# A ranking tower on one core: transposes by 64 samples through the product ring, dense layers per tile, new orders

## The chip, the core and the metric

The kernel runs on one NeuronCore of a Trainium2 chip. TensorE (PE) multiplies matrices into PSUM, VectorE (DVE) and ScalarE (ACT) work on PSUM and SBUF, GpSimd (POOL) here only issues gathers, and SyncE (SP) issues the other transfers. Each engine has its own queue and runs it in order; semaphores tie them together. The metric is device time in microseconds (us), less is better.

## What is computed

For 1024 samples, 32 embedding rows of 64 numbers are gathered, one per table. Each pair of features i < j has a 64x64 matrix of its own, and gives one number per sample. With the 32 row sums and 16 dense inputs this makes 544 inputs of a three-layer network.

```python
e = jnp.stack([tbl_0[ids[:, 0]], ..., tbl_31[ids[:, 31]]], axis=1)
z = jnp.sum(x, axis=-1)
outer = jnp.einsum('bpd,pde,bpe->bp', xi, kernels, xj)      # 496 pairs
h = jnp.concatenate([z, outer, dense_ctx], axis=1)
h = jnp.maximum(h @ W_top1 + b_top1, 0.0)                   # 544 -> 512
h = jnp.maximum(h @ W_top2 + b_top2, 0.0)                   # 512 -> 256
y = h @ W_top3
```

Everything is float32.

## The kernel before

The samples are cut into 8 tiles of 128 (`ROWS`). Two features side by side are a duo; there are 16. POOL gathers the rows of a tile into `x` (samples on partitions), the highest feature first, 32 gathers a tile, three tiles deep (L299 to L309). PE transposes x duo by duo, so that `xt` has features on partitions; four duos are a batch, written to the PSUM tile `bank` and copied to `xt` by ACT (L589).

The 496 pairs are cut into 31 units of 16 pairs (`UNITS`, L52). For each unit PE makes `y`, x times the pair matrices, in one of three PSUM slots of two banks (`Y_SLOTS`); then DVE multiplies it with the other feature. There are two kinds:

- Summed units (19): samples stand on partitions, "upright" or, for the last one, "within". PE makes `y` at L350 with `xt` as weights. DVE multiplies with `x` into `prod` (L546, L538; five slots, `R_SLOTS`), and the sums over 64 columns are shared: DVE reduces the first pairs at once (L506), ACT the other 8 or 9 one by one (L573). They come out in `h_in`, samples on partitions.
- Across units (12): pairs stand on partitions. PE makes `y` at L338 with the matrices as weights, DVE multiplies with `xt` into `prod_t` (L525; six slots), and PE sums over partitions by products with `picks` into `acc`: `fold` (L370), once for two units. `fold_z` (L381) adds the 32 row sums. ACT copies `acc` to `hin_t` (L626).

When a tile's sums are done, PE transposes `h_in` (the part "h", L411) through `bank`, and ACT copies it to `hin_t` (L593, L595). The dense layers run for two tiles at once, as products 256 columns wide, through `bank`: `l1` four times (L389, relu at L578), `l2` twice (L397, L600), `l3` (L404, L604). A table written by hand, `parts_of` (L129), says ahead of which unit each fold, transpose and layer stands on PE. ACT empties the bank two units ahead of its sums (`EVACUATED_AHEAD`). Tiles 2 and 4 hold the four `l1`, tiles 3 and 5 `l2` and `l3`, tile 6 all seven; tile 7 holds tile 6's alone ("s1", "s2", "s3"), and tile 7's own layers come at the end, at L471 and behind it.

PE's order is the table's; DVE multiplies unit u, then reduces unit u - 1 (L554). DVE and PE wait for each other through `y_ready` and `prod_done`: `y` of a unit waits until the unit three before is multiplied (L330). Units 0, 1, 7 and 16 are the first that need another batch of x (`FIRST_UNIT`). The pair matrices come in seven transfers of SP, some held back behind gathers (`K_CHUNK_AFTER`). The result leaves in four transfers of 256 values.

## Time and profile before

| | |
|---|---|
| Median of 3 runs | 463.11 us (461.73 to 463.71) |
| The profiled execution | 463.78 us, its span 462.0 us |
| Busy in the span | PE 397.7 us (86%), DVE 372.4 (81%), ACT 359.1 (78%), POOL 242.4 (52%) |
| Granted TensorE clock, mean | 0.978 |
| DMA | 19.33 MB, 42 GB/s on average; a gather lands 2.5 us after its issue (median) |
| A copy of a batch of x by ACT (L589) | 0.58 us for 512 columns, 32 times |
| Weight loads on PE | 269.1 us (58%), beside the products |

A matmul in float32 is recorded as two instructions, so that "x16" is eight products. In the lists of instructions a product is followed by what it writes and reads, `y<-xt,k_sb`, the number of partitions and columns written by one, and how many stand in a row. "64*128" in a row of the trace is the part of the array used: 64 rows, 128 columns.

A timeline row is start, duration from the first start to the last end, engine, line, instruction and count; in brackets is how long the engine sat idle before it, and who ended that. A row of the chain is start, duration, and who held the end at that time. Products are pipelined, so the time that one group takes of PE is the distance from its start to the next group's.

### The profile page before, as it was taken

The numbers are of one execution on the slowest core, as the hardware profiler recorded it, in microseconds if no ns is written. First come the engines' busy times: TensorE is split into PE (matmuls) and PEld (weight loads), VectorE is DVE, ScalarE is ACT, GpSimd is POOL, SyncE is SP. The second block draws the span as 40 slices with busy tenths as digits, with TensorE's granted clock in tenths as the row PEclk, the third lists the DMA queues.
The fourth block names the chain that finished last, engine by engine and source line by source line (L and its number), as shares of the span: only waits on it lengthen the run. The fifth ranks groups of instructions, "written<-read, shape, count | busy, mean of one in ns | idle before, by whom it ended". The sixth has DMA issues, their size and how long they took to land.

```text
span 462.0 us, 11759 instructions
## 1 busy us (share of the span) xinstructions
PE 397.7 (86%) x3920; PEld 269.1 (58%) x3920; DVE 372.4 (81%) x460; ACT 359.1 (78%) x2748; POOL 242.4 (52%) x262
## 2 busy tenths in 40 slices
PE   0276799898989999899989999999989999899882
PEld 0164445664467666665666666665666667676462
DVE  0145889999987988899888988899897877879940
ACT  1044879979995889879995889879995789958980
POOL 5777777777777777777777775777100000000000
PEclk9998999999989999999989999999999999999997
DMA  5687111111111111112411111113200000000000
GB/s 184 233 312 243 27 29 27 28 28 30 28 29 27 29 27 28 28 31 24 33 26 30 27 28 22 29 29 24 13 3 2 2 0 4 0 2 2 2 1 2
DMA packets 13261, 19.33 MB, mean 42 GB/s; under 512 B 7952, under 2 KB 7952, under 8 KB 12432
## 3 DMA queue, kind: packets, MB, share of 16 engines
q0 software_dynamic: 8192, 8.40, 11.3%
q1 hardware_dynamic: 5008, 10.17, 6.3%
q8 instruction: 31, 0.51, 0.5%
q14 instruction: 30, 0.25, 0.2%
HBM read 18.55 MB, written 0.00 MB: 40 GB/s over the span
## 4 chain that ended last, share of the span: by engine, by line
PE 54%; ACT 17%; DVE 12%; issue 9%; POOL 5%; DMA 2%; DVEq 0%
PE y L350 18%; ACT prod L573 15%; PE y L338 11%; PE acc L370 8%; PE bank L389 7%; DVE prod L546 5%; POOL x L306 5%; DVE prod_t L525 4%; PE bank L397 3%; PE bank L319 3%; DVE h_in L506 3%; PE acc L381 1%; DMA x<-in_tbl_dram,ids_sb 1%; ACT xt L589 1%; DMA ids_sb<-in_ids_dram 1%
## 5 line engine op out<-in xcount | busy, mean ns | idle before, releaser
L573 ACT ACTIVATE prod<-prod 128x64 f32<-128x64 f32 x1328 | 318.3, 243 | 43.3 <-DVE prod L546 40.9
L306 POOL DMA_INDIRECT x<-in_tbl_dram,ids_sb x256 | 241.7, 944 | 82.5 <-issue 77.1
L573 ACT ACTIVATION_READ_ACCUMULATOR prod<-prod 128x1 f32 x1328 | 251.2, 189 | 0.1
L546 DVE TENSOR_TENSOR prod<-y,x 128x1024 f32<-128x1024 f32 (+2 forms) x192 | 175.5, 951 | 47.6 <-PE y L350 35.9
L350 PE MATMUL y<-k_sb,xt 64*128 64x512 f32 (+4 forms) x1024 | 173.0, 461 | 12.3 <-DVE prod L546 5.0
L525 DVE TENSOR_TENSOR prod_t<-y,xt 128x1024 f32<-128x1024 f32 x96 | 116.8, 1217 | 13.6 <-PE y L338 13.4
L338 PEld LDWEIGHTS y<-xt,k_sb 64*128 64x128 f32 x1536 | 99.9, 194 | 43.9 <-issue 18.5
L350 PEld LDWEIGHTS y<-k_sb,xt 64*128 64x128 f32 x1024 | 80.1, 192 | 61.5 <-issue 27.2
L338 PE MATMUL y<-xt,k_sb 64*128 64x128 f32 x1536 | 107.6, 283 | 9.6 <-DVE prod L546 7.2
L506 DVE TENSOR_REDUCE h_in<-prod 128x7 f32<-128x448 f32 (+1 forms) x152 | 94.7, 628 | 0.0
L370 PE MATMUL acc<-prod_t,picks 128*32 128x256 f32 x768 | 47.4, 386 | 0.0
L319 PE MATMUL bank<-ident,x 128*128 128x128 f32 x128 | 22.5, 302 | 26.6 <-DMA x<-in_tbl_dram,ids_sb 23.9
L589 ACT ACTIVATE xt<-bank 128x512 f32<-128x512 f32 x32 | 18.7, 584 | 27.1 <-PE bank L319 27.0
L319 PEld LDWEIGHTS bank<-ident,x 128*128 128x128 f32 x128 | 14.5, 150 | 39.6 <-issue 32.3
L389 PE MATMUL bank<-hin_t,w 128*128 128x256 f32 (+1 forms) x160 | 34.1, 362 | 0.0
L370 PEld LDWEIGHTS acc<-prod_t,picks 128*32 128x32 f32 x768 | 22.9, 111 | 17.5 <-issue 3.5
L389 PEld LDWEIGHTS bank<-hin_t,w 128*128 128x128 f32 x160 | 26.4, 190 | 5.6 <-issue 1.5
L578 ACT ACTIVATE h_t<-bank,bias 128x256 f32<-128x256 f32 (+1 forms) x16 | 6.9, 446 | 16.1 <-PE bank L389 16.1
L538 DVE TENSOR_TENSOR prod<-y,x 128x512 f32<-128x512 f32 x16 | 10.3, 687 | 10.7 <-PE y L350 10.7
L397 PE MATMUL bank<-h_t,w 128*128 128x256 f32 (+1 forms) x80 | 16.0, 347 | 0.7 <-ACT h_t L578 0.7
L397 PEld LDWEIGHTS bank<-h_t,w 128*128 128x128 f32 x80 | 12.3, 190 | 4.0 <-issue 2.3
L381 PE MATMUL acc<-xt,picks 128*32 128x256 f32 x128 | 8.7, 379 | 0.0
(33 smaller groups left out, 47.7 us busy)
## 6 DMA issues: line engine op xcount, KB each, us to landing
x<-in_tbl_dram,ids_sb POOLq DMA_INDIRECT x256, 2.5
k_sb<-in_L_rec_kernels_dram SPq DMA_DIRECT2D x2, 1024.0 KB, 5.7
k_sb<-in_L_rec_kernels_dram SPq DMA_DIRECT2D x1, 2048.0 KB, 7.8
k_sb<-in_L_rec_kernels_dram SPq DMA_DIRECT2D x1, 1792.0 KB, 12.4
k_sb<-in_L_rec_kernels_dram SPq DMA_DIRECT2D x1, 1280.0 KB, 8.1
w<-in_W_top_dram SPq DMA_DIRECT2D x1, 1280.0 KB
k_sb<-in_L_rec_kernels_dram SPq DMA_DIRECT2D x1, 512.0 KB, 4.2
w<-in_W_top_dram SPq DMA_DIRECT2D x1, 512.0 KB
```

Of the source, the lines that this page charges most:

```text
L306: nc.gpsimd.indirect_dma_start(x[:, t % X_SLOTS, f * DIM:(f + 1) * DIM], None, tables[f], bass.IndirectOffsetOnAxis(ap=ids_sb[:, t, f:f + ...
L319: last = nc.tensor.transpose(bank[:, n * ROWS:(n + 1) * ROWS], x[:, t % X_SLOTS, a * ROWS:(a + 1) * ROWS], ident[:, :])
L338: last = nc.tensor.matmul(dst[:, side * SIDE_COLS + m * ROWS:side * SIDE_COLS + (m + 1) * ROWS], k_sb[half, u * SIDE_COLS + m * ROWS:u * S ...
L350: last = nc.tensor.matmul(dst[:, side * SIDE_COLS + place * DIM:side * SIDE_COLS + (place + count) * DIM], xt[half, t % 2, c, :], k_sb[hal ...
L370: last = nc.tensor.matmul(acc[32 * quad:32 * quad + 32, 0:2 * ROWS], pick(2 * g + half), prod_t[:, slot, at:at + 2 * ROWS], start=g == 0 a ...
L389: last = nc.tensor.matmul(dst, w1[:, b, n * 128:(n + 1) * 128], hin_t[:, b, k * ROWS:(k + wide) * ROWS], start=b == 0, stop=b == BLOCKS - 1)
L397: last = nc.tensor.matmul(dst, w2[:, j, n * 128:(n + 1) * 128], h1_t[:, j, k * ROWS:(k + wide) * ROWS], start=j == 0, stop=j == H1 // 128 - 1)
L506: nc.vector.tensor_reduce(h_in[:, t % 2, r * UNIT_PAIRS:r * UNIT_PAIRS + mine], prod[:, unit % R_SLOTS, 0:mine * DIM].rearrange("b (p e) - ...
L525: done = nc.vector.tensor_tensor(prod_t[:, v % T_SLOTS, :].rearrange("p (n b) -> p n b", b=ROWS), y[unit % Y_SLOTS][:, :].rearrange("p (n ...
L546: done = nc.vector.tensor_tensor(made[:, :, cols], from_y[:, :, cols], both.to_broadcast([128, 2, count * DIM]), ALU.mult)
L573: done = nc.scalar.activation(cols, cols, ACT.Copy, accum_out=h_in[:, t % 2, at:at + 1])
L589: done = nc.scalar.activation(xt[:, t % 2, a:a + BATCH_DUOS, :].rearrange("p a b -> p (a b)"), bank[:, :], ACT.Copy)
```

## The change

1. x and h are transposed by 64 samples: each piece is turned in two halves, rows 0 to 63 and 64 to 127, which go to the two banks of a slot of `y`. So turns take a place in one ring (`RING`) with the units' `y`, and no longer use `bank`. A turn of x is 2 duos in tile 0, 4 in tiles 1 and 2, 8 behind (`turn_duos`). ACT copies a turn at once (L704, L710, L711).
2. 14 units are across and 17 summed. Which square of features is which is a list (`SUMMED_SQUARES`), and units of tile 0 are sorted by the lowest duo they need. From tile 1 on summed (S) and across (T) units are mixed by `KINDS`, with "within" as the 14th summed one. The unit at place p of tile t is `ORDERS[t][p]`.
3. ACT sums as many pairs per unit as `ACT_PAIRS` says, 138 a tile (137 in tile 0), and DVE 134.
4. Dense layers run per tile, 128 columns wide, one tile behind. `b_top1` is a row of `w1`, met by a row of ones. `l3` writes one row, and each tile's result leaves in a transfer of 128 values in one row.
5. Places of folds, turns and layers, and how far ahead ACT empties them, are new tables. At the end relus are shared by ACT and DVE, and `l2` goes piece by piece behind them.

```diff
+SUMMED_SQUARES = [(11, 12), (10, 12), (7, 8), (6, 8), (5, 8), (4, 8), (3, 4), (2, 4), (1, 4), (0, 4)]
+def square(a, c):
+    return upright((a, c, 4)) if (a, c) in SUMMED_SQUARES else across(a, c)
...
+KINDS = "STTSSSTTSTTSSSTTTSTTSSTSSSTSTSS"
+WITHIN_AT = 13
+def mixed(kinds, within_at):
+    summed = [u for u in SUMMED if UNITS[u] != WITHIN]
+    summed.insert(within_at, UNITS.index(WITHIN))
+    left = {"S": iter(summed), "T": iter(ACROSS)}
+    return [next(left[kind]) for kind in kinds]
...
+ORDERS = [list(range(UPT))] + [mixed(KINDS, WITHIN_AT)] * (TILES - 1)
...
+def lowest_duo(u):
+    kind, what = UNITS[u]
+    return 0 if kind == "within" else min(what) if kind == "across" else min(run[0] for run in what)
+def turn_duos(t):
+    return GATHER_DUOS if t == 0 else 4 if t < 3 else 8
+def turn_waited_for(t, p):
+    return (DUOS - 1 - min(lowest_duo(u) for u in ORDERS[t][:p + 1])) // turn_duos(t)
...
-K_CHUNK_AFTER = {3: 0, 5: 1}
+K_CHUNK_AFTER = {2: 0, 3: 1, 5: 3}
...
-ACT_PAIRS_OF_TILE = 166
-ACT_PAIRS = [(r + 1) * ACT_PAIRS_OF_TILE // SPT - r * ACT_PAIRS_OF_TILE // SPT for r in range(SPT)]
-EVACUATED_AHEAD = 2
...
+FIRST_ACT_PAIRS = [4, 4, 9, 5, 12, 8, 11, 9, 7, 7, 7, 10, 9, 12, 7, 6, 10]
+ACT_PAIRS = [14, 4, 8, 6, 4, 9, 5, 11, 8, 8, 8, 9, 9, 14, 7, 7, 7]
+EVACUATED_AHEAD = {'x': 3, 'h': 3, 'l1': 4, 'l2': 3, 'l3': 1, 'fold': 2}
+FIRST_FOLDS = ((16, 3), (27, 3), (30, 1))
+FOLDS = ((15, 3), (27, 3), (30, 1))
+Z_WITH = 2
+MLP_AT = {'h': 5, 'l1a': 8, 'l1b': 11, 'l2': 21, 'l3': 22}
+X_AT = {1: (-4, 1, 5, 14), 2: (-2, -3, 1, 13), 3: (-1, 2)}
...
-        for r, u in ((1, 1), (2, 7), (3, 16)):
-            parts[u].append(("x", 0, r))
+        for r in range(DUOS // turn_duos(t)):
+            parts[min(p for p in range(UPT) if turn_waited_for(t, p) >= r)].append(("x", 0, r))
     else:
-        parts[4].append(("h", t - 1))
-        parts[5].append(("x", t, 2))
-        parts[13].append(("x", t, 3))
-    for n, u in enumerate((9, 18, 30)):
-        parts[u] += [("fold", t, 2 * n), ("fold", t, 2 * n + 1)]
...
+        for r, p in enumerate(X_AT[min(t, 3)]):
+            if p >= 0:
+                parts[p].append(("x", t, r))
+        parts[MLP_AT["h"]].append(("h", t - 1))
     if t < LAST:
-        parts[26].append(("x", t + 1, 0))
-        parts[30].append(("x", t + 1, 1))
-    m = t // 2 - 1
...
+RING = [entry for t in range(TILES) for p in range(UPT)
+        for entry in [part for part in PARTS[t][p] if part[0] in ("x", "h")] + [("y", t, p)]]
...
-            gathers_in(sp, 0, 2)
...
-                if t >= 3 and t % 2:
-                    m = t // 2 - 1
-                    sp.wait_ge(bank_drained, filled(("l3", m)))
-                    sp.dma_start(out_v[m], y_out[:, :], allow_slow_non_contiguous=True).then_inc(out_done, 16)
-            sp.wait_ge(bank_drained, filled(("s3", 1)))
-            sp.dma_start(out_v[LAST // 2], y_out[:, :], allow_slow_non_contiguous=True).then_inc(out_done, 16)
-            sp.wait_ge(out_done, 16 * (TILES // 2))
+            for t in range(TILES):
+                sp.wait_ge(bank_drained, filled(("l3", t)))
+                sp.dma_start(out_v[t:t + 1, :], y_out[:, t * ROWS:(t + 1) * ROWS]).then_inc(out_done, 16)
+            sp.wait_ge(out_done, 16 * TILES)
...
-            def transpose_x(t, r):
-                gathers_in(pe, t, r)
-                for n in range(BATCH_DUOS):
-                    a = DUOS - BATCH_DUOS * (r + 1) + n
-                    last = nc.tensor.transpose(bank[:, n * ROWS:(n + 1) * ROWS],
-                                               x[:, t % X_SLOTS, a * ROWS:(a + 1) * ROWS], ident[:, :])
-                return last
...
+            def slot_free(entry):
...
+                at = RING.index(entry) - Y_SLOTS
+                if at >= 0:
+                    before = RING[at]
+                    if before[0] == "y":
+                        pe.wait_ge(prod_done, before[1] * UPT + before[2] + 1)
+                    else:
+                        pe.wait_ge(turned_out, turned(before))
+            def turn(entry):
+                kind, t = entry[0], entry[1]
+                if kind == "x":
+                    duos = turn_duos(t)
+                    first = DUOS - duos * (entry[2] + 1)
+                    for batch in range(entry[2] * duos // GATHER_DUOS, (entry[2] + 1) * duos // GATHER_DUOS):
+                        gathers_in(pe, t, batch)
+                    pieces = [x[:, t % X_SLOTS, a * ROWS:(a + 1) * ROWS] for a in range(first, first + duos)]
+                else:
+                    pe.wait_ge(dve_summed, (t + 1) * SPT)
+                    pe.wait_ge(act_summed, (t + 1) * SPT)
+                    pe.wait_ge(dense_in[t % 2], (t // 2 + 1) * 16)
+                    pieces = [h_in[:, t % 2, b * 128:min((b + 1) * 128, SUM_COLS)] for b in range(SUM_BLOCKS)]
+                slot_free(entry)
+                for n, piece in enumerate(pieces):
+                    for k in range(2):
+                        rows = slice(k * TURN_COLS, (k + 1) * TURN_COLS)
+                        at = k * SIDE_COLS + n * TURN_COLS
+                        last = nc.tensor.transpose(slot(entry)[0:piece.shape[1], at:at + TURN_COLS], piece[rows, :],
+                                                   ident[rows, rows])
+                last.then_inc(turned_in, 1)
...
-                wait(pe, prod_done, unit + 1 - Y_SLOTS)
-                dst = y[unit % Y_SLOTS]
+                slot_free(("y", t, p))
+                dst = slot(("y", t, p))
...
                 for b in blocks:
-                    last = nc.tensor.matmul(dst, w1[:, b, n * 128:(n + 1) * 128],
-                                            hin_t[:, b, k * ROWS:(k + wide) * ROWS],
+                    last = nc.tensor.matmul(dst, w1[:, b, n * 128:(n + 1) * 128], hin_t[:, b, :],
                                             start=b == 0, stop=b == BLOCKS - 1)
...
+                if kind == "l1":
+                    if part[2] == 0:
+                        wait(pe, bank_drained, filled(("l1", t, 1)) - 1)
+                        pe.wait_ge(acc_drained, t + 1)
+                        pe.wait_ge(turned_out, turned(("h", t)))
+                    for n in (2 * part[2], 2 * part[2] + 1):
+                        last = layer1(bank[:, n * ROWS:(n + 1) * ROWS], n, range(BLOCKS))
...
+            pe.wait_ge(prod_done, units)
+            for j in range(4):
+                if j % 2:
+                    pe.wait_ge(dve_cut, j // 2 + 1)
+                else:
+                    pe.wait_ge(act_cut, j // 2 + 1)
+                for n in range(H2 // 128):
+                    last = layer2(tail_l2[n], n, (j,))
+            last.then_inc(tail_filled, 1)
+            pe.wait_ge(act_cut, 3)
+            pe.wait_ge(dve_cut, 3)
```

On PE, between tiles 3 and 4 of the kernel before: the last folds and z of a tile, a batch of x, "within" (the 128x64 rows), then units 0 to 3 and the transposes of the sums (L411).

```order
L370 MATMUL acc<-prod_t,picks 32x256 x16
L381 MATMUL acc<-xt,picks 32x256 x8
L319 MATMUL bank<-ident,x 128x128 x4
L350 MATMUL y<-k_sb,xt 128x64 x16
L350 MATMUL y<-k_sb,xt 128x384 x2
L350 MATMUL y<-k_sb,xt 128x128 x2
L338 MATMUL y<-xt,k_sb 128x128 x8
L350 MATMUL y<-k_sb,xt 128x384 x2
L350 MATMUL y<-k_sb,xt 128x128 x2
L338 MATMUL y<-xt,k_sb 128x128 x8
L411 MATMUL bank<-ident,h_in 128x128 x2
L411 MATMUL bank<-ident,h_in 64x128
```

The same place now, from tile 3 on: a turn of 8 duos (L430), z (L492), the last fold (L481), the tile's last unit, the next tile's places 0 and 1, the second turn, places 2 to 4, and the turn of the sums.

```order
L430 MATMUL y<-ident,x 128x64 x16
L492 MATMUL acc<-xt,picks 32x256 x8
L481 MATMUL acc<-prod_t,picks 32x256 x8
L461 MATMUL y<-k_sb,xt 128x512 x2
L461 MATMUL y<-k_sb,xt 128x384 x2
L461 MATMUL y<-k_sb,xt 128x128 x2
L449 MATMUL y<-xt,k_sb 128x128 x8
L430 MATMUL y<-ident,x 128x64 x16
L449 MATMUL y<-xt,k_sb 128x128 x8
L461 MATMUL y<-k_sb,xt 128x512 x4
L430 MATMUL y<-ident,h_in 128x64 x4
L430 MATMUL y<-ident,h_in 32x64 x2
```

The two batches that stood on the bank are turns in the ring of `y`, twice as large, and "within" has gone from this place.

On ACT, around the same end of a tile before: sums (L573), the copy of `acc`, a batch of x, and the copies of the transposed sums.

```order
L573 ACTIVATE prod,h_in<-prod 128x64 x26
L626 ACTIVATE hin_t<-acc 128x2x128
L589 ACTIVATE xt<-bank 128x512
L573 ACTIVATE prod,h_in<-prod 128x64 x35
L593 ACTIVATE hin_t<-bank 128x2x128
L595 ACTIVATE hin_t<-bank 64x128
L573 ACTIVATE prod,h_in<-prod 128x64 x9
L589 ACTIVATE xt<-bank 128x512
```

And now, with the sums at L691, the copies of turns at L704, that of `acc` at L737, and the relu of `l1` at L720:

```order
L691 ACTIVATE prod,h_in<-prod 128x64 x40
L704 ACTIVATE xt<-y 128x1024
L691 ACTIVATE prod,h_in<-prod 128x64 x7
L737 ACTIVATE hin_t<-acc 128x256
L691 ACTIVATE prod,h_in<-prod 128x64 x7
L704 ACTIVATE xt<-y 128x1024
L691 ACTIVATE prod,h_in<-prod 128x64 x21
L710 ACTIVATE hin_t<-y 128x256
L711 ACTIVATE hin_t<-y 32x128
L691 ACTIVATE prod,h_in<-prod 128x64 x18
L720 ACTIVATE h_t<-bank 128x512
```

Before the copies of h stand 35 sums behind the last copy of x there, and now 21; the copies of x are of 1024 columns, and the relu of `l1` is one of 512.

On PE at the start before: batches of four duos, and the first units that need them.

```order
L319 MATMUL bank<-ident,x 128x128 x4
L350 MATMUL y<-k_sb,xt 128x384 x2
L350 MATMUL y<-k_sb,xt 128x128 x2
L319 MATMUL bank<-ident,x 128x128 x4
L338 MATMUL y<-xt,k_sb 128x128 x8
L350 MATMUL y<-k_sb,xt 128x384 x2
L350 MATMUL y<-k_sb,xt 128x128 x2
```

And now:

```order
L430 MATMUL y<-ident,x 128x64 x8
L461 MATMUL y<-k_sb,xt 128x384 x2
L461 MATMUL y<-k_sb,xt 128x128 x2
L430 MATMUL y<-ident,x 128x64 x4
L461 MATMUL y<-k_sb,xt 128x512 x4
L430 MATMUL y<-ident,x 128x64 x4
L461 MATMUL y<-k_sb,xt 128x256 x4
L449 MATMUL y<-xt,k_sb 128x128 x8
L461 MATMUL y<-k_sb,xt 128x384 x2
```

The second batch stood ahead of all units but the first; now turns of two duos (x4) stand ahead of the first unit that needs each.

## Rows read from the trace of the kernel before

**Rows 1.** Busy time by stage, seven tiles, their sum and mean.

```profile
sum 362.00, PE 339.99 PEld 229.44 DVE 325.36 ACT 311.53 POOL 184.59; mean PE 48.57 PEld 32.78 DVE 46.48 ACT 44.50 POOL 26.37
```

**Rows 2.** One line, the copy of `acc`: count, ns min/median/max, first and last start.

```profile
L626 ACT ACTIVATE hin_t<-acc x8: 357/383/383, 79.0 to 440.9; 128x256 f32<-128x256 f32 x8
```

**Rows 3.** The chain that ended last, in tile 4: start, us, what.

```profile
237.31 0.87 PE bank L411 x3
...
281.92 0.60 PE bank L319 x4
...
283.14 5.05 ACT prod L573 x43
```

**Rows 4.** The same chain in tile 3, by line.

```profile
by line: ACT prod L573 49.6%; PE y L350 11.5%; PE y L338 10.9%; PE bank L397 7.5%; issue 4.6%; PE acc L370 3.6%; DVE prod L546 3.3%; PE bank L319 2.4%; DVE prod_t L525 2.3%; ACT xt L589 1.8%; DVE h_in L506 1.4%; ACT hin_t L593 0.5%; ACT hin
```

**Rows 5.** Timeline of PE in tile 4.

```profile
242.94 2.43 PE L389 MATMUL bank<-hin_t,w 128*128 128x256 f32 x10
245.30 1.13 PE L350 MATMUL y<-k_sb,xt 64*128 64x512 f32 x4
...
247.25 1.93 PE L370 MATMUL acc<-prod_t,picks 128*32 128x256 f32 x32
249.11 1.13 PE L350 MATMUL y<-k_sb,xt 64*128 64x512 f32 x4
250.07 1.06 PE L338 MATMUL y<-xt,k_sb 64*128 64x128 f32 x16
250.96 1.03 PE L350 MATMUL y<-k_sb,xt 64*128 64x512 f32 x4
251.82 1.06 PE L338 MATMUL y<-xt,k_sb 64*128 64x128 f32 x16
252.81 0.66 PE L319 MATMUL bank<-ident,x 128*128 128x128 f32 x4
253.40 1.13 PE L350 MATMUL y<-k_sb,xt 64*128 64x512 f32 x4
```

**Rows 6.** Timeline of DVE in tile 4, two rows behind idle time.

```profile
246.63 1.23 DVE L546 TENSOR_TENSOR prod<-y,x 128x1024 f32<-128x1024 f32 x1 [1.58 <-ACT h_t L578]
...
284.48 1.29 DVE L538 TENSOR_TENSOR prod<-y,x 128x512 f32<-128x512 f32 x2 [1.31 <-PE y L350]
```

**Rows 7.** Groups by line and form: busy us, mean ns of one, idle before.

```profile
L573 ACT ACTIVATE prod<-prod 128x64 f32<-128x64 f32 x1328 | 318.3, 243 | 43.3 <-DVE prod L546 40.9 <-issue 1.8
...
L338 PEld LDWEIGHTS y<-xt,k_sb 64*128 64x128 f32 x1536 | 99.9, 194 | 43.9 <-issue 18.5 <-DVE prod L546 15.7 <-DVE prod_t L525 8.1
...
L506 DVE TENSOR_REDUCE h_in<-prod 128x7 f32<-128x448 f32 x112 | 67.6, 610 | 0.0
...
L506 DVE TENSOR_REDUCE h_in<-prod 128x8 f32<-128x512 f32 x40 | 27.1, 677 | 0.0
```

**Rows 8.** Timeline of the start: POOL, PE and DVE.

```profile
4.95 0.94 POOL L306 DMA_INDIRECT x<-in_tbl_dram,ids_sb  x1 [0.30 <-issue]
...
24.89 1.09 PE L319 MATMUL bank<-ident,x 128*128 128x128 f32 x4 [5.96 <-DMA x<-in_tbl_dram,ids_sb]
...
37.88 0.64 PE L319 MATMUL bank<-ident,x 128*128 128x128 f32 x4 [2.86 <-DMA x<-in_tbl_dram,ids_sb]
...
41.37 1.22 DVE L546 TENSOR_TENSOR prod<-y,x 128x1024 f32<-128x1024 f32 x1 [3.43 <-PE y L350]
```

**Rows 9.** Timeline of the end: DVE, PE and ACT.

```profile
444.01 1.14 DVE L506 TENSOR_REDUCE h_in<-prod 128x7 f32<-128x448 f32 x2
...
448.08 0.27 PE L411 MATMUL y<-ident,h_in 128*64 128x128 f32 x1
...
449.50 0.88 ACT L578 ACTIVATE h_t<-y,bias 128x128 f32<-128x128 f32 x3
...
450.52 2.02 PE L397 MATMUL bank<-h_t,w 128*128 128x128 f32 x16 [0.65 <-ACT h_t L578]
```

**Rows 10.** Waits of SP's queue: us in total, times, longest.

```profile
SPq L184 <- DMA out_dram<-y_out: 7.1, 1, 7.1
```

442 lines of the change are left out of this document (226 added, 216 removed).

## The prediction

> **What bounds the kernel now.** I read first how long a tile takes. The copy of the transposed-product sums out of `acc` (L626) comes once per tile; from its first to its last start lie seven tiles [rows 2], (440.9 - 79.0) / 7 = 51.7 us each. So the profiled execution of 463.8 us (span 462.0) is a start of 79.0 us, seven tiles of 51.7, 21.1 us behind them, and 1.8 us outside the span. Next, the load of each engine in those tiles [rows 1]: PE 48.6 us, DVE 46.5, ACT 44.5. No engine fills 51.7, and the three are within 4 us of each other, so the chain must say who holds whom. In tile 4 (234 to 286 us) it runs over PE alone from the transpose of the sums at 237.3 to the transpose of x at 282.5, 45 us, and then over ScalarE's row sums (5.05 us in one piece) [rows 3]. In tile 3 ScalarE's row sums are 49.6% of the chain [rows 4]. So even tiles, which hold the four wide `l1` products, are PE's; odd tiles are ScalarE's, above all where rows of summed units follow each other (units 24 to 30 and 0, 2, 4). VectorE is never the holder for long, but starves when PE does something other than `y`: 1.6 us behind an `l1` product, 1.3 us before "within" [rows 6].
>
> **PE's work per tile, by starts in its stream** [rows 5]. An upright unit takes 0.86 us (250.96 to 251.82), across 0.89 (from 250.07), two folds 1.86 (0.93 each), four transposes 0.59 (252.81 to 253.40), one `l1` part of ten records 2.36 (242.94 to 245.30). Whatever leaves the 64-row form costs 0.1 us going (across 0.99 from 251.82, in place of 0.89) and 0.1 coming back (upright 0.96 from 249.11, in place of 0.86). Before: 30 units at 0.9 and "within" at 1.9 (28.9), six folds (5.6), z and visits (1.5), four batches of x at 0.75 (3.1), h about 1.0, dense layers (4 x 2.5 with their visits and some 4.9 for `l2` and `l3`, over two tiles: 7.4). Sum 47.5.
>
> - **Transposes by 64 samples.** 16 duos become 32 half transposes, still 16 pairs on the two row halves. The trace has no such instruction. The nearest row is an across unit: 16 records on alternating row halves, 64 rows by 128 columns, each behind its own weight load, take 0.89 us, 0.11 per pair of records [rows 5]. The weight load of 194 ns [rows 7] is thus passed twice as often as its length allows, so halves do overlap. I take 16 x 0.11 = 1.8 us, and no change of form: 3.1 becomes 1.8, and h 1.0 becomes 0.4: **-1.9 us**. The other bound is no overlap: 32 x 0.148 (0.59 / 4) = 4.7 us, +1.6 for x, about +1 in all. The Trainium skill (TensorE: Matmul & The Clock Gate, section "LDWEIGHTS (loading the stationary operand)") speaks against the cut: a weight load takes as long for few rows as for 128, since its time goes by columns. By that alone 32 loads of 107 ns, an estimate from its formula, would be 3.4 us, more than the 3.1 us now. The trace does not contradict that for one load, but loads for the two row halves run side by side in it, at 0.11 us per pair [rows 5].
> - **14 units across, not 12:** one more group of folds, **+0.95 us**. The product itself costs the same (0.86 against 0.89).
> - **Dense layers per tile:** `l1` is 40 records of 128 columns and `l2` 16, at 0.126 (2.02 / 16 [rows 9]) 7.1 us, with `l3` and four visits 7.8 against 7.4: **+0.3**. But each tile has the same, where before even tiles had 10 us and odd ones 4.9.
>
> PE: 47.5 - 1.9 + 0.95 + 0.3 = 46.9 us.
>
> **VectorE and ScalarE.** A reduce costs 0.610 for 7 pairs and 0.677 for 8 [rows 7]: 0.067 per pair and 0.14 fixed. 19 reduces with 138 pairs become 17 with 134: -0.5 us. Two multiplies change kind at the same price. DVE: 46.5 becomes 46.0. ScalarE sums 166 pairs a tile now, 138 then (the new list), at 0.240 each (318.3 / 1328 [rows 7]): -6.7 us. Copies stay about equal (0.58 for 512 columns by the table of the profile, one of 1024 about 1.0 as an estimate in place of two). ACT: 44.5 becomes 38.
>
> **The period.** ScalarE drops out as a holder: with summed and across units mixed, its longest stretch (positions 20 to 30, 69 pairs, 16.6 us) lies beside 17.5 us of VectorE's work. PE (46.9) and VectorE (46.0) remain, joined by three `y` slots, and now three turns per tile stand in these slots, each until ScalarE has copied it. With three units queued VectorE has 3.4 to 5.3 us of work (1.13 across, since the 1.23 of a record [rows 6] overlaps the next start by 0.1, and 1.78 with a reduce). The bursts on PE are 2.4 us before positions 8 and 11, 2.9 before 15 and 27, and 2.9 to 3.0 with a slot gone before 30. I expect VectorE to starve some 0.5 us at 11, 1 us at 28 to 30, 0.5 to 1 us behind the turn at 2 and h at 5, and PE to idle in between, where it is 0.2 to 0.9 us faster per unit. I take 49.5 us: 2.6 above the greater load, where it was 4.2 above before. Bounds: 47.3 (the load and hardly a wait) and 51.7 (what ScalarE gave is taken by the slots). 51.7 to 49.5 over 7 tiles and the 20 of 31 units of tile 0 that run behind the gathers: 7.65 x 2.2 = **-16.8 us**.
>
> **New waits.** PE waits in `slot_free` ahead of a turn; folds, z and the next `y` queue behind it, and VectorE waits for that `y`. ScalarE waits for `turned_in` with the sums of the coming units behind it; VectorE needs those only five sums later (`R_SLOTS`), some 8 us, which covers a wait of 1 to 3 us. SP waits for `w1` before the bias row, with tile 0's `dense` load behind it, which is wanted only at position 5 of tile 1; its outputs now stand behind the last `dense` load, which costs nothing until the last one. Transposes leave the bank, so that dense layers no longer wait for them or they for these. Each of these is taken at nothing; without its cover the first costs what rival 3 says.
>
> **The start.** The gathers set it: one each 1.25 us (0.94 and 0.30), the second at 4.95; the 16th is there at 24.9, the 24th at 37.9 [rows 8], late, since the kernel's own loads run beside it. Before, units 1 to 6 wait for 16, units 7 to 15 for 24; VectorE sat idle 3.4 us until unit 7 at 41.4 [rows 8]. By the new `lowest_duo`, units 1 and 2 go with 12 gathers (20 us), 3 to 6 with 16 (25), 7 to 10 with 20 (30 to 32.6), 11 to 15 with 24 (37.9). VectorE's work for 7 to 10 is 5.8 us, so it is done near 39.5, and unit 11 starts near 41 where unit 7 did. Four units at 1.67 (51.7 / 31): **-6.7 us**. Bounds: -3 (each of eight small turns stalls PE on its own copy) and -9. What hides the added turns is VectorE's queue.
>
> **The tail.** The last unit's reduce ends at 445.15, but the last transpose waits for ScalarE's sums and starts at 448.08 [rows 9]. With less behind it and 7 pairs (1.7 us) in place of 9, ScalarE should end 1 us behind VectorE, not 2.9: -1.9. Four relus in a row (1.15 us) are shared by two engines, and `l2` starts behind the first: -0.8; the second pair -0.3. **-3.0 us**, bounds -1 and -4.5.
>
> **The last output.** SP waits 7.1 us for it [rows 10]: 256 values of 4 bytes, one apart. It becomes one row of 512 bytes. The nearest landing is 2.5 us, the gathers' median in the table of the profile. **-4.5 us**, bounds 0 and -5.
>
> Sum: 463.8 - 6.7 - 16.8 - 3.0 - 4.5 = 432.8. The profiled execution lies 0.7 above the median of the runs (463.11), so I say **432.5**; with its own bounds 424 to 442. All terms but the period give -14.2.
>
> **Rivals.** (1) The slots take all: the period stays 51.7, since a turn holds one of three slots for its 0.9 us, ScalarE's arrival and 1.0 us of copy, or since the halves do not overlap (PE then 49.8, with 2 us of waits). 463.8 - 14.2 = 449.6. For it: VectorE already starves with three free slots [rows 6]. Against it: 6.7 us less on ScalarE. Chance 0.17. (2) PE and VectorE run nearly full, 47.3: 449.6 - 7.65 x 4.4 = 416. For it: PE's 45 us without a gap in tile 4. Against it: two engines of equal load and short queues. 0.13. (3) Slower: ScalarE comes late to each of the three turns, because it copies in its fixed order behind up to 14 sums (3.4 us). PE has two slots left, 1.8 us of work, and idles 3.4 + 1.1 - 1.8 = 2.7 us per turn, 8.1 a tile; with unpaired halves (+2.9) 46.9 + 8.1 + 2.9 = 57.9, less what coincides with VectorE's queue, say 56: 449.6 + 7.65 x 4.3 = 482. It decides from a period of 53.6 (14.2 / 7.65 above 51.7), some 2 us per turn. Against it: copies are placed three units ahead and ScalarE has 11 us to spare. 0.07. The forecast has 0.60, and 0.03 go to a mild form of (3), a period near 53.5.
>
> Half a per cent is about what a measurement can tell from no change. Slower by more is rival 3, 0.07; within it is its mild form, 0.03; faster 0.90. The range reaches to rival 1 and to the edge of rival 2: 416 to 452.
>
> **What would show it.** L737 (the copy out of `acc`) every 49.5 us, from about 70 us on; ACT's row sums absent from the middle of the chain; transposes 16 pairs at about 0.11 us; no wait of PE on L704 over 1 us; VectorE idle about 3.5 us a tile behind PE; unit 11 at VectorE near 41 us; the last wait of SP near 2.5 us. Wrong would be: halves one behind the other, PE waiting for L704 in every tile, L704 itself late behind sums, or a later landing of gathers 17 to 24.

## The result and the profile after

The changed kernel takes 436.06 us (median of 4 runs, 433.55 to 437.31), the kernel before 463.41 (4 runs beside them, 461.73 to 465.02): a ratio of 0.9403, 95% interval 0.935 to 0.9457. The forecast was 432.5. The profiled execution took 437.31 us, against 463.78: 26.5 us less.

The period first. These are the copy out of `acc` (count, ns min/median/max, first and last start), the sum row of the windows of its seven tiles, and the head of the chain of waits from 123 to 371 us, all of the changed kernel.

```profile
L737 ACT ACTIVATE hin_t<-acc x8: 357/361/383, 73.3 to 421.1; 128x256 f32<-128x256 f32 x8
```

```profile
sum 347.80, PE 332.39 PEld 245.45 DVE 323.52 ACT 262.15 POOL 189.25; mean PE 47.48 PEld 35.06 DVE 46.22 ACT 37.45 POOL 27.04
```

```profile
by line: PE y L461 30.5%; PE y L449 23.8%; PE acc L481 12.7%; PE bank L499 9.8%; DVE prod L657 6.4%; PE bank L506 4.0%; issue 3.3%; ACT prod L691 2.7%; PE acc L492 2.3%; DVE h_in L614 1.7%; PE y L430 1.2%; PE bank L513 1.1%; ACT xt L704 0.2
```

A tile takes (421.1 - 73.3) / 7 = 49.69 us, where it took 51.7 [rows 2]. PE's load fell from 48.57 to 47.48 us a tile, VectorE's from 46.48 to 46.22, ScalarE's from 44.50 to 37.45 [rows 1]. ScalarE's sums were 49.6% of the chain in an odd tile [rows 4]; they are 2.7% of it over five tiles. The chain is PE's, with pieces of VectorE between. So all 26.5 us can be laid out:

| part | before | after | difference |
|---|---|---|---|
| up to the first copy out of `acc` | 79.0 | 73.3 | -5.7 |
| seven periods | 361.9 | 347.8 | -14.1 |
| from the last copy to the end of the span, without SP's wait | 21.1 - 7.1 = 14.0 | 14.4 - 0.8 = 13.6 | -0.4 |
| SP's wait for the last output | 7.1 | 0.8 | -6.3 |

Two things hide in these sums. First, the 5.7 us of the start are given back at once. Tile 1 already holds dense layers now, which it did not before, and takes 53.74 us instead of 47.49, so the second copy out of `acc` starts at 127.07 against 126.52. The gain comes from the six tiles behind it, 294.0 us in place of 314.4, and from the end. Second, the mean of 49.69 is not a typical tile. The granted clock was 1.00 in the tiles from 177.51 to 323.55, and each of these three took 48.68 us, with PE busy 46.68 us, VectorE 46.05 and ScalarE 37.36.

Now one tile. PE's timeline of the changed kernel (start, us, what, idle time before it in brackets with its releaser):

```profile
222.60 0.66 PE L430 MATMUL y<-ident,x 64*128 64x64 f32 x16
223.19 1.07 PE L492 MATMUL acc<-xt,picks 128*32 128x256 f32 x16
...
227.78 0.66 PE L430 MATMUL y<-ident,x 64*128 64x64 f32 x16
230.03 1.16 PE L449 MATMUL y<-xt,k_sb 64*128 64x128 f32 x16 [1.59 <-DVE prod L657]
...
233.64 1.13 PE L461 MATMUL y<-k_sb,xt 64*128 64x256 f32 x8 [0.33 <-DVE prod L657]
234.87 2.06 PE L449 MATMUL y<-xt,k_sb 64*128 64x128 f32 x32
```

And VectorE's, the four places of a tile where it waits for PE longer than 0.2 us:

```profile
226.23 1.23 DVE L657 TENSOR_TENSOR prod<-y,x 128x1024 f32<-128x1024 f32 x1 [0.90 <-PE y L461]
...
245.74 2.35 DVE L657 TENSOR_TENSOR prod<-y,x 128x1024 f32<-128x1024 f32 x2 [0.87 <-PE y L461]
...
259.93 1.23 DVE L657 TENSOR_TENSOR prod<-y,x 128x1024 f32<-128x1024 f32 x1 [0.23 <-PE y L461]
...
269.74 1.29 DVE L657 TENSOR_TENSOR prod<-y,x 128x512 f32<-128x512 f32 x2 [0.44 <-PE y L461]
```

A turn of 8 duos is 16 half transposes and takes 0.59 us, start to start (222.60 to 223.19). In front of the `y` at 230.03 PE waits 1.59 us for VectorE: the second turn holds a slot of the ring and PE has run ahead. VectorE waits 2.4 us for PE in this tile (0.90 + 0.87 + 0.23 + 0.44). By the trace PE and VectorE hold each other in turns, and neither waits long. Over all seven tiles VectorE is idle 49.69 - 46.22 = 3.5 us a tile, and 48.68 - 46.05 = 2.6 us in a middle tile.

The start: a piece of the chain, then PE, VectorE and a window (its columns: length, busy time and count of PE, PEld, DVE, ACT, POOL, the granted clock, DMA share, GB/s).

```profile
17.44 6.32 DMA x<-in_tbl_dram,ids_sb
```

```profile
23.80 0.48 PE L430 MATMUL y<-ident,x 64*128 64x64 f32 x4 [5.45 <-DMA x<-in_tbl_dram,ids_sb]
...
34.05 0.34 PE L430 MATMUL y<-ident,x 64*128 64x64 f32 x4 [0.59 <-DVE prod_t L636]
36.04 2.08 PE L449 MATMUL y<-xt,k_sb 64*128 64x128 f32 x16 [1.65 <-DVE prod L657]
```

```profile
44.71 1.23 DVE L636 TENSOR_TENSOR prod_t<-y,xt 128x1024 f32<-128x1024 f32 x1 [0.19 <-PE y L449]
```

```profile
36.00:43.00 7.00, 6.89 (x44) 5.07 (x44) 5.23 (x6) 2.93 (x25) 5.26 (x6) 0.55 0.66 219
423.50:429.30 5.80, 5.72 (x35) 5.47 (x35) 0.60 (x1) 2.06 (x16) 0.00 (x0) 0.71 0.00 0
```

The 12th gather, issued at 17.44, lands 6.32 us later, so its turn starts at 23.80. The turn behind the 20th starts at 34.05. From 36 to 43 us the granted clock is 0.55 of full speed, close to the lower of PE's two levels, 1.2 GHz. Unit 11 reaches VectorE at 44.71.

The end, and SP's last wait (us in total, times, longest):

```profile
423.54 0.41 PE L520 MATMUL bank<-ident,h_in 128*128 128x128 f32 x2 [2.03 <-DVE h_in L614]
...
424.23 2.48 PE L499 MATMUL y<-hin_t,w 128*128 128x128 f32 x12
...
428.99 0.27 PE L520 MATMUL y<-ident,h_in 128*32 128x128 f32 x1
429.30 0.27 ACT L763 ACTIVATE hin_t<-y 32x128 f32<-32x128 f32 x1 [3.26 <-PE y L520]
```

```profile
SPq L262 <- DMA out_dram<-y_out: 0.8, 1, 0.8
```

PE waits 2.03 us for VectorE's last reduce, then runs the products behind it at a mean granted clock of 0.71 (the window row of 423.50, above). The x12 at 424.23 take 0.2 us per record. ScalarE's sums are done at 426.04 (3.26 us of idle time before 429.30), but the last transpose, which needs them, starts only at 428.99.

### The profile page after: what moved, and what is told of

The parts are those of the page before. It is cut to its first block, busy times and chain, and to the rows that moved or that the text cites. A ratio compares the mean times of both kernels' runs of the same rounds, so it can differ in the third digit from the quotient of the medians.

```text
span 435.5 us, 12599 instructions
## 1 busy us (share of the span) xinstructions
PE 388.6 (89%) x4557; PEld 284.4 (65%) x4557; DVE 370.9 (85%) x447; ACT 302.0 (69%) x2289; POOL 242.9 (56%) x262
## 4 chain that ended last, share of the span: by engine, by line
PE 76%; DVE 11%; issue 5%; POOL 2%; ACT 2%; DMA 2%; DVEq 0%
PE y L461 27%; PE y L449 21%; PE acc L481 12%; PE bank L499 8%; DVE prod L657 8%; PE bank L506 3%; POOL x L393 2%; DVE h_in L614 2%; PE acc L492 2%; ACT prod L691 2%; DMA x<-in_tbl_dram,ids_sb 1%; PE y L430 1%; PE y L499 1%; PE bank L513 1%; DVE prod_t L636 1%
## 5 line engine op out<-in xcount | busy, mean ns | idle before, releaser
L691 ACT ACTIVATE prod<-prod 128x64 f32<-128x64 f32 x1103 | 264.0, 241 | 36.9 <-DVE prod L657 36.7
L691 ACT ACTIVATION_READ_ACCUMULATOR prod<-prod 128x1 f32 x1103 | 206.8, 188 | 0.0
L657 DVE TENSOR_TENSOR prod<-y,x 128x1024 f32<-128x1024 f32 (+3 forms) x176 | 157.2, 925 | 46.0 <-PE y L461 45.3
L461 PE MATMUL y<-k_sb,xt 64*128 64x512 f32 (+4 forms) x960 | 153.6, 448 | 4.3 <-DVE prod L657 2.8
L636 DVE TENSOR_TENSOR prod_t<-y,xt 128x1024 f32<-128x1024 f32 x112 | 135.6, 1216 | 5.8 <-PE y L449 5.1
L449 PE MATMUL y<-xt,k_sb 64*128 64x128 f32 x1792 | 121.2, 281 | 15.3 <-DVE prod L657 12.9
L614 DVE TENSOR_REDUCE h_in<-prod 128x8 f32<-128x512 f32 (+7 forms) x136 | 90.2, 669 | 0.0
L481 PE MATMUL acc<-prod_t,picks 128*32 128x256 f32 x896 | 53.1, 381 | 0.0
L481 PEld LDWEIGHTS acc<-prod_t,picks 128*32 128x32 f32 x896 | 27.3, 110 | 18.5 <-DVE prod_t L636 0.5
L704 ACT ACTIVATE xt<-y 128x1024 f32<-128x1024 f32 (+2 forms) x26 | 17.9, 687 | 28.8 <-PE y L430 28.7
L499 PE MATMUL bank<-hin_t,w 128*128 128x128 f32 x280 | 35.0, 280 | 0.0
L430 PE MATMUL y<-ident,x 64*128 64x64 f32 x256 | 13.1, 230 | 22.0 <-DMA x<-in_tbl_dram,ids_sb 20.3
L720 ACT ACTIVATE h_t<-bank 128x512 f32<-128x512 f32 x7 | 4.2, 597 | 39.2 <-PE bank L499 39.2
L430 PEld LDWEIGHTS y<-ident,x 64*128 64x128 f32 x256 | 11.9, 143 | 26.8 <-issue 15.2
L506 PE MATMUL bank<-h_t,w 128*128 128x128 f32 x112 | 14.4, 281 | 0.0
```

What stands on the lines that cost most here:

```text
L430: last = nc.tensor.transpose(slot(entry)[0:piece.shape[1], at:at + TURN_COLS], piece[rows, :], ident[rows, rows])
L449: last = nc.tensor.matmul(dst[:, side * SIDE_COLS + m * ROWS:side * SIDE_COLS + (m + 1) * ROWS], k_sb[half, u * SIDE_COLS + m * ROWS:u * S ...
L461: last = nc.tensor.matmul(dst[:, side * SIDE_COLS + place * DIM:side * SIDE_COLS + (place + count) * DIM], xt[half, t % 2, c, :], k_sb[hal ...
L481: last = nc.tensor.matmul(acc[32 * quad:32 * quad + 32, 0:2 * ROWS], pick(2 * g + half), prod_t[:, slot, at:at + 2 * ROWS], start=g == 0 a ...
L499: last = nc.tensor.matmul(dst, w1[:, b, n * 128:(n + 1) * 128], hin_t[:, b, :], start=b == 0, stop=b == BLOCKS - 1)
L506: last = nc.tensor.matmul(dst, w2[:, j, n * 128:(n + 1) * 128], h1_t[:, j, :], start=j == 0, stop=j == H1 // 128 - 1)
```

## The experiments

Each run stands beside runs of the kernel before on the same chip, and its ratio is to them. The changed kernel itself was not run again with them, and the medians of the kernel before differ by up to 2.0 us between chips (463.07 to 465.05). The changed kernel's own four executions differ by their clock: 437.31 us at a mean granted clock of 0.980, 436.24 and 435.89 at 0.984, 433.55 at 0.992. The profiled one is the slowest. So the mean period, which holds tiles at a lower clock, is a coarse measure: in four traces whose tiles 1 to 7 are the same code it is 49.36, 49.54, 49.56 and 49.69. A single middle tile at a granted clock of 1.00 is a fine one, from one start of the copy out of `acc` to the next:

| kernel | copies out of `acc` | one tile | against 48.68 |
|---|---|---|---|
| the changed kernel | 226.19, 274.87 | 48.68 | |
| coarse turns in tile 0; other order at the end; later transfers | 227.70, 276.39; 222.92, 271.60; 175.60, 224.28 | 48.69; 48.68; 48.68 | 0.0 |
| whole transposes | 226.04, 275.25 | 49.21 | +0.53 |
| twelve across | 226.04, 275.30 | 49.26 | +0.58 |
| ScalarE with 166 pairs | 226.58, 275.91 | 49.33 | +0.65 |
| "within" last | 225.41, 274.95 | 49.54 | +0.86 |
| both halves of `l1` together | 280.21, 330.06 | 49.85 | +1.17 |
| tile 0's order in all tiles | 289.14, 340.76 | 51.62 | +2.94 |
| the old kernel with the output as a row, an even and an odd tile | 227.15, 328.22 | 50.54 | +1.86 |

**The old kernel with the last output as a row.** The third layer's operands are swapped, so that the results of two tiles are one row.

```diff
-    last = nc.tensor.matmul(dst, h2_t[:, j, k * ROWS:(k + 1) * ROWS], w3[:, j:j + 1],
+    last = nc.tensor.matmul(dst, w3[:, j:j + 1], h2_t[:, j, k * ROWS:(k + 1) * ROWS],
...
-    sp.dma_start(out_v[m], y_out[:, :], allow_slow_non_contiguous=True).then_inc(out_done, 16)
+    sp.dma_start(out_v[m:m + 1, :], y_out[:, :]).then_inc(out_done, 16)
```

> The kernel before, with one edit: the third layer swaps its operands, so that its result is a row on one partition, and each result transfer is one row of 256 values. Theory: the last transfer of 256 single values was what SP waited 7.1 us for (0.8 us in the changed kernel), so that 6.3 us go: 463.4 becomes 457. Rival: the 7.1 us are the program's own end and not the transfer's form: no change, 463.

Measured: 454.86 us against 463.07, ratio 0.9819 (0.9776 to 0.9862). SP's last wait and the copy out of `acc`, from its trace:

```profile
SPq L184 <- DMA out_dram<-y_out: 0.8, 1, 0.8
```

```profile
L626 ACT ACTIVATE hin_t<-acc x8: 368/383/384, 78.6 to 437.7; 128x256 f32<-128x256 f32 x8
```

The wait falls from 7.1 to 0.8 us here too, and 6.3 of the 8.2 us are this wait. The theory had stopped at 457. The rest lies mainly in the tiles, 51.30 us in the mean in place of 51.7, and goes at least in part with the clock: it is 1.00 in all seven tiles here, where the profiled kernel before has 0.97 in two.

**Whole transposes in the same places.** The turns stay in the ring, at the same places, but each duo is one transpose of 128 samples.

```diff
-    for k in range(2):
-        ...
-        last = nc.tensor.transpose(slot(entry)[0:piece.shape[1], at:at + TURN_COLS], piece[rows, :], ident[rows, rows])
+    last = nc.tensor.transpose(slot(entry)[0:piece.shape[1], n * ROWS:(n + 1) * ROWS], piece, ident[:, :])
```

> The changed kernel, with x and h transposed by 128 samples again, in the same places of the same ring. Theory: PE's time counts in the period; a turn of 8 duos takes 0.49 to 0.59 us in halves and would take 8 x 0.148 = 1.2 whole, with 0.2 for each change of form: some 2 us more PE per tile, of which 1 to 2 reach the period: 436 becomes 443 to 451. Rival: the queue of three slots hides it, and the ring alone brought the gain: 436 to 438.

Measured: 437.40 us, ratio 0.9442 (0.94 to 0.9483); the period is 49.91. PE in its trace (its lines stand 3 lower):

```profile
222.32 1.09 PE L427 MATMUL y<-ident,x 128*128 128x128 f32 x8
223.34 1.07 PE L489 MATMUL acc<-xt,picks 128*32 128x256 f32 x16
...
230.17 1.16 PE L446 MATMUL y<-xt,k_sb 64*128 64x128 f32 x16 [1.06 <-DVE prod L654]
```

```profile
226.38 1.22 DVE L654 TENSOR_TENSOR prod<-y,x 128x1024 f32<-128x1024 f32 x1 [1.43 <-PE y L458]
```

A turn takes 1.02 us where the halves take 0.59, so the halves save PE 0.43 per turn. Behind the second turn PE now waits 1.06 us, where it waited 1.59, so there the halves only turned work into waiting. Behind the first turn VectorE waits 1.43 us, where it waited 0.90, and these 0.53 us are what a middle tile is longer. The halves are worth 0.53 us a tile, less than the 1 to 2 us of the theory. The medians hide part of it, because these executions had a granted clock of 0.992 to 1.000: the two at 0.992 took 437.8 us, and the changed kernel's one at 0.992 took 433.55.

**One order for all tiles.** Every tile takes tile 0's order (its alternation of kinds, "within" last), with tile 0's shares of ScalarE and folds, which belong to it.

```diff
-ORDERS = [list(range(UPT))] + [mixed(KINDS, WITHIN_AT)] * (TILES - 1)
+ORDERS = [list(range(UPT))] * TILES
...
-    return FIRST_ACT_PAIRS[r] if t == 0 else ACT_PAIRS[r]
+    return FIRST_ACT_PAIRS[r]
...
-    for n, (p, count) in enumerate(FOLDS if t else FIRST_FOLDS):
+    for n, (p, count) in enumerate(FIRST_FOLDS):
```

> The changed kernel with tile 0's order (and its sums' shares and folds) in all tiles, 'within' last. Theory: the mixed order keeps ScalarE and PE from holding by turns; with tile 0's order, where 'within' (1.9 us on PE) stands behind z and folds at the tile's end, the period grows by 0.5 to 2 us: 440 to 451. Rival: kinds alternate in that order as well, and what counts is ScalarE's smaller load: 435 to 438.

Measured: 461.53 us, ratio 0.9948 (0.9921 to 0.9975), 10 runs; the period is 53.19, as (444.4 - 72.1) / 7. PE and VectorE in its trace:

```profile
242.46 2.27 PE L461 MATMUL y<-k_sb,xt 64*128 64x512 f32 x12 [1.50 <-DVE prod L657]
...
247.63 1.14 PE L461 MATMUL y<-k_sb,xt 64*128 64x384 f32 x8 [1.57 <-DVE prod L657]
```

```profile
232.69 1.29 DVE L657 TENSOR_TENSOR prod<-y,x 128x768 f32<-128x768 f32 x2 [0.75 <-PE y L461]
...
238.73 1.29 DVE L649 TENSOR_TENSOR prod<-y,x 128x512 f32<-128x512 f32 x2 [1.83 <-PE y L461]
...
254.88 1.23 DVE L657 TENSOR_TENSOR prod<-y,x 128x1024 f32<-128x1024 f32 x1 [1.07 <-PE y L461]
...
260.15 1.23 DVE L636 TENSOR_TENSOR prod_t<-y,xt 128x1024 f32<-128x1024 f32 x1 [1.19 <-PE y L449]
```

PE's waits for VectorE in `y` of summed units over the whole execution (us, times, longest), and below it the same pair of the changed kernel, with the larger wait that it has in across units:

```profile
PE y L461 <- DVE prod L657: 26.0, 29, 1.6
```

```profile
PE y L461 <- DVE prod L657: 2.8, 7, 0.6
PE y L449 <- DVE prod L657: 12.9, 11, 1.6
```

This is the largest effect of all, beyond the theory's 451: 3.5 us a tile in the mean, 2.94 in a middle tile at the full clock. VectorE waits 5.5 us a tile for PE (0.75 + 1.83 + 1.07 + 1.19 above, and 0.41 and 0.25 at two more places) where it waited 2.4, and PE waits for VectorE behind the second turn and the turn of the sums (1.50 and 1.57 us). With this order the rest of the change makes a tile longer than it was before, by 1.5 us in the mean and by 1.1 in a middle tile (51.62 against 50.54). Two reservations: tile 0's order is not the old kernel's, and the turns and dense layers kept the places that were chosen for the mixed order. So the run shows what this combination costs, not what the order alone does with places chosen for it.

**Coarse turns in tile 0.** Turns of 4 duos where the changed kernel has `GATHER_DUOS`.

```diff
-    return GATHER_DUOS if t == 0 else 4 if t < 3 else 8
+    return 4 if t < 3 else 8
```

> The changed kernel with turns of 4 duos in tile 0 too, so that units 1 and 2 wait for 16 gathers and units 7 to 10 for 24. Theory: the finer turns are what brought the 5.7 us of the start: 436 becomes 440 to 442. Rival: since the 12th gather came only at 23.8 us and units 7 to 10 ran at half the clock, finer turns bring little, and the start's gain is the shorter tile 0: 436 to 437.5.

Measured: 439.10 us, ratio 0.9483 (0.9448 to 0.9518). The first copy out of `acc` starts at 76.0 in place of 73.3, the period is 49.36. The first copy lies between 71.2 and 73.3 in the other runs with fine turns, so the finer turns are worth 2.7 to 4.8 us; 2.7 is the comparison of two starts with nearly the same lower clock (0.58 and 0.55 in 36 to 43 us).

**Twelve units across, as before.** 12 across and 19 summed units in the mixed order, with 166 pairs on ScalarE.

```diff
-SUMMED_SQUARES = [(11, 12), (10, 12), (7, 8), (6, 8), (5, 8), (4, 8), (3, 4), (2, 4), (1, 4), (0, 4)]
+SUMMED_SQUARES = [(11, 12), (10, 12), (7, 8), (6, 8), (5, 8), (4, 8), (3, 4), (2, 4), (1, 4), (0, 4), (1, 8), (0, 8)]
...
-KINDS = "STTSSSTTSTTSSSTTTSTTSSTSSSTSTSS"
+KINDS = "STTSSSTTSTTSSSTTSSTSSSTSSSTSTSS"
...
+FIRST_ACT_PAIRS = [(r + 1) * 166 // SPT - r * 166 // SPT for r in range(SPT)]
+ACT_PAIRS = FIRST_ACT_PAIRS
...
+FIRST_FOLDS = ((16, 3), (27, 2), (30, 1))
+FOLDS = ((15, 3), (27, 2), (30, 1))
```

> The changed kernel with two squares (lowest features) summed again: 12 units across and 19 summed, six groups of folds, and 166 pairs a tile for ScalarE, 8 or 9 per unit as before the change; mixed order and half transposes stay. Theory: ScalarE is back at a load of 44.5 us and holds parts of a tile, while PE is spared one group of folds (0.9 us): period 50.5 to 51.5 us in place of 49.7, 442 to 449. Rival: the kind of two units and ScalarE's load do not matter, only the order does: 434 to 437.

Measured: 435.73 us against 464.84, ratio 0.9371 (0.9322 to 0.9421); the period is 49.84. In total it is level with the changed kernel, against the theory's 442 to 449. A middle tile is 0.58 us longer, and the end is shorter: 11.5 us from the last copy out of `acc` to the span's end (433.2), without an idle time of PE before the transpose of the 256 sums. ScalarE's row sums are only 3.4% of its chain from 123 to 371 us, although ScalarE is busy 43.7 us in a middle tile.

**ScalarE as loaded as before.** Only its share: 166 pairs a tile in place of 138, the 28 taken from VectorE.

```diff
-ACT_PAIRS = [14, 4, 8, 6, 4, 9, 5, 11, 8, 8, 8, 9, 9, 14, 7, 7, 7]
+ACT_PAIRS = [14, 7, 10, 8, 6, 11, 7, 12, 10, 10, 10, 11, 11, 14, 9, 8, 8]
```

> The changed kernel with 166 pairs a tile for ScalarE from tile 1 on (and 106 for VectorE) in place of 138 and 134, nothing else. Theory: ScalarE's load goes from 37.5 to 44.2 us, VectorE's from 46.2 to 44.3; if ScalarE's relief was needed for the period, it grows by 0.5 to 2 us a tile: 440 to 450. Rival: PE with its order sets the period, ScalarE has room to spare, and a lighter VectorE starves no less: 433 to 437.

Measured: 437.74 us, ratio 0.9403 (0.9354 to 0.9453); the period is 50.0. One tile of it:

```profile
222.00:272.00 50.00, 47.62 (x590) 35.23 (x588) 44.88 (x57) 44.50 (x348) 37.78 (x40) 1.00 0.16 29
```

And the head of its chain of waits from 123 to 371 us:

```profile
by line: ACT prod L691 41.9%; PE y L449 10.5%; PE bank L499 9.8%; PE y L461 8.6%; issue 6.9%; DVE prod L657 6.6%; PE acc L481 5.8%; DVE prod_t L636 4.0%; ACT xt L704 2.9%; DVE h_in L614 0.9%; ACT hin_t L737 0.4%; ACT hin_t L710 0.4%; PE acc
```

In this stretch of 50 us ScalarE is busy 44.50 us, as long as before [rows 1], and it holds the chain again: its sums are 41.9% of it, where they are 2.7% in the changed kernel. Yet a middle tile is only 0.65 us longer than the changed kernel's (49.33), and still 1.2 shorter than the old one's (50.54). So the 28 pairs are what took ScalarE out of the chain here, and that was worth little: without it in the chain, PE and VectorE take almost as long. Where its sums stand counts as well: with the same number spread evenly, in the run with twelve across, its share of the chain was 3.4%.

**Another order at the end.** PE waits for the last reduce behind, not ahead of, the first layer's products of the blocks that are ready.

```diff
-            use_bank(("turn", LAST))
             pe.wait_ge(acc_drained, TILES)
...
             layer1(tail_banks[3], 3, (0, 1))
+            use_bank(("turn", LAST))
```

> The changed kernel with one edit at the end: the transpose of the first 256 sums stands behind the products of the first layer that do not need them, as before the change, and not ahead of them. Theory: PE no longer sits idle 2.0 us ahead of that transpose, so its clock does not fall to half for the 24 records behind it, and the last transpose comes when ScalarE is done (426) and not at 429: 2 to 3 us less, 433 to 434. Rival: PE idles elsewhere in the tail and the clock falls all the same: 435.5 to 437.

Measured: **431.99 us**, ratio 0.9299 (0.9257 to 0.934), below the changed kernel's interval of 0.935 to 0.9457. From its timeline and a window:

```profile
419.03 1.50 PE L499 MATMUL y<-hin_t,w 128*128 128x128 f32 x12
```

```profile
418.00:423.50 5.50, 5.02 (x39) 3.94 (x35) 2.66 (x4) 4.15 (x32) 0.00 (x0) 1.00 0.00 0
```

PE has the products of 419.03 where it had stood idle, the clock stays at 1.00, and twelve records take 1.50 us, not 2.48. The last copy out of `acc` (418.1) is 11.7 us ahead of the span's end (429.8), where it was 14.4: 2.7 us less. But 1.6 of these are the clock alone. The run with later transfers, below, has the changed kernel's order at the end and the same idle time, and its clock did not fall (window 421.70 to 427.30 at 1.00):

```profile
421.75 0.41 PE L520 MATMUL bank<-ident,h_in 128*128 128x128 f32 x2 [2.03 <-DVE h_in L614]
...
422.44 1.50 PE L499 MATMUL y<-hin_t,w 128*128 128x128 f32 x12
```

Its end takes 432.1 - 419.3 = 12.8 us, and the runs with coarse turns and with whole transposes have 12.8 and 12.7. So the new order itself is worth 1.1 us. Executions at the same mean clock agree with that: 432.11 against 433.55 at 0.992, 434.65 against 436.24 and 435.89 at 0.984. Seven traces have an idle time of 2.03 to 2.16 us at this place; the clock fell behind it in four (also with tile 0's order, with "within" last and with `l1` together) and not in three. Behind 3.34 us, in the run with 166 pairs, it fell too. The three traces without this idle time kept 1.00. This is the fastest kernel of the study.

**Later weight transfers.** Of the seven transfers of pair matrices the fourth and the sixth, with what stands behind each, are held back for four more gathers: behind 12 in place of 8, and behind 20 in place of 16.

```diff
-K_CHUNK_AFTER = {2: 0, 3: 1, 5: 3}
+K_CHUNK_AFTER = {2: 0, 3: 2, 5: 4}
```

> The changed kernel with two groups of pair matrices sent later: those for units 7 to 15 after 12 gathers, not 8, and the last two after 20, not 16. Theory: the 12th gather landed 6.3 us after its issue since these transfers ran beside it; it comes at 20 and not at 23.8 us, the 20th at 30 and not at 34, and the start is 2 to 4 us shorter: 432 to 434. Rival: the transfers only move onto the gathers behind, or units 7 to 10 then wait for their matrices: 435.5 to 438.

Measured: 435.91 us, ratio 0.9361 (0.9319 to 0.9403); first copy out of `acc` at 72.5, period 49.54. PE and a window:

```profile
19.75 0.48 PE L430 MATMUL y<-ident,x 64*128 64x64 f32 x4 [1.40 <-DMA x<-in_tbl_dram,ids_sb]
...
28.18 0.48 PE L430 MATMUL y<-ident,x 64*128 64x64 f32 x4 [3.69 <-DMA x<-in_tbl_dram,ids_sb]
```

```profile
24.00:36.00 12.00, 7.71 (x58) 5.96 (x56) 7.64 (x11) 5.70 (x46) 9.01 (x10) 0.72 0.77 290
```

The 12th gather's turn does start at 19.75, as the forecast had had it, 4.05 us earlier. But the 16th's starts at 28.18, as before (28.33), for the transfers now lie on the gathers behind; and the lower clock came in 24 to 36 us instead of 36 to 43. The start gained 0.8 us, no more than scatter: in the runs with fine turns and the old places of the transfers, the first copy lies between 71.2 and 73.3.

**"Within" last, all else mixed.**

```diff
-WITHIN_AT = 13
+WITHIN_AT = 16
```

> The changed kernel with 'within' as the last unit of tiles 1 to 7 instead of place 25; kinds stay mixed. With tile 0's order in all tiles the period was 53.2 us in place of 49.7. Theory: the place of 'within' makes half of it or more: behind the turn, z and the last fold its 1.9 us make a burst of 4.5 us on PE, against a queue of 3.4 to 5.3: period +1 to +2, 443 to 450. Rival: the alternation of the other units makes it: 436 to 439.

Measured: 439.85 us against 465.05, ratio 0.9483 (0.9426 to 0.954); the period is 50.09. VectorE ahead of "within":

```profile
226.24 1.29 DVE L649 TENSOR_TENSOR prod<-y,x 128x512 f32<-128x512 f32 x2 [1.83 <-PE y L461]
```

The place of "within" is 0.4 us a tile in the mean, and 0.86 of the 2.94 in a middle tile at the full clock. The theory had asked for half.

**The old kernel with "within" earlier.** Unit 25 in place of unit 30.

```diff
+UNITS = UNITS[:25] + [WITHIN] + UNITS[25:30]
```

> The kernel before with one edit: 'within' stands as unit 25 and no longer last (units 25 to 29 move back by one). Theory: the order alone helps without ring, halves or per-tile layers: VectorE's wait ahead of 'within' (10.7 us in eight tiles) goes, half of it comes back elsewhere: period -0.5 to -1.5, 452 to 460. Rival: in this kernel ScalarE's sums hold the end of a tile, and it stays within 2 us of 464.

Measured: 474.69 us (468.88 to 476.21), ratio 1.0154 (1.0068 to 1.024), so slower by 0.7 to 2.4%, against both the theory and its rival; the period is 53.24. PE at the start of a tile:

```profile
241.34 0.52 PE L412 MATMUL bank<-ident,h_in 128*128 128x128 f32 x3 [1.46 <-ACT prod L574]
...
243.47 1.02 PE L320 MATMUL bank<-ident,x 128*128 128x128 f32 x4 [0.55 <-ACT hin_t L596]
244.42 3.28 PE L339 MATMUL y<-xt,k_sb 64*128 64x128 f32 x32
```

In the old kernel "within" at the end had given ScalarE the time for its last sums. Now PE waits for them (1.46 and 0.55 us) and then runs 32 records in 3.28 us, where as many took 2.06 at the full clock in the changed kernel's tile (from 234.87). The granted clock is 0.93 to 0.97 in six of the seven tiles, and the mean of the execution is 0.948; the fastest one, 468.88 us, had 0.971. So part of the loss, perhaps most, is the clock. How much the order costs by itself is not separated.

**Both halves of `l1` together.**

```diff
-MLP_AT = {'h': 5, 'l1a': 8, 'l1b': 11, 'l2': 21, 'l3': 22}
+MLP_AT = {'h': 5, 'l1a': 8, 'l1b': 8, 'l2': 21, 'l3': 22}
```

> The changed kernel with the two halves of the first layer together ahead of place 8, in place of 8 and 11: one burst of 4.9 us on PE in place of two of 2.4. Theory: what the new tables do is keep each burst below VectorE's queue (3.4 to 5.3 us); a burst of 4.9 with the unit behind it starves VectorE by 1 to 2 us a tile: 443 to 451. Rival: VectorE's idle time is only moved: 435 to 438.

Measured: 443.52 us, ratio 0.9539 (0.9477 to 0.9602); the period is 50.94.

```profile
246.89 1.29 DVE L657 TENSOR_TENSOR prod<-y,x 128x768 f32<-128x768 f32 x2 [2.34 <-PE y L461]
```

5 us of PE's work in a piece empties VectorE's queue: it waits 2.34 us behind it, where it waited 0.87 behind the second half. That is 1.17 us in a middle tile for the same work (1.25 in the mean, with the clock at 0.97 in two of the other tiles).

**Three edits in one:** twelve across, the other end, the later transfers.

```diff
-KINDS = "STTSSSTTSTTSSSTTTSTTSSTSSSTSTSS"
+KINDS = "STTSSSTTSTTSSSTTSSTSSSTSSSTSTSS"
... (and the other lines of twelve across, as above)
-K_CHUNK_AFTER = {2: 0, 3: 1, 5: 3}
+K_CHUNK_AFTER = {2: 0, 3: 2, 5: 4}
...
-            use_bank(("turn", LAST))
             pe.wait_ge(acc_drained, TILES)
...
             layer1(tail_banks[3], 3, (0, 1))
+            use_bank(("turn", LAST))
```

> The changed kernel with three edits that were level or faster alone: twelve units across with 166 pairs for ScalarE, the tail's order, and the later matrices. If they add up: 464 x (0.9403 - 0.0104 - 0.0042 - 0.0032), 428. Rival: only the tail's part is real, 431 to 432.

Measured: 436.06 us, ratio 0.9387 (0.9344 to 0.9429); first copy out of `acc` at 73.6, period 49.84, 12.1 us from the last one to the span's end. The theory of 428 is out, and so is its rival of 431 to 432: the edits don't add. The run with twelve across alone explains the end, for it took 11.5 us there without the edit; PE had no idle time to fill. The start is no better, with a granted clock of 0.72 in 24 to 36 us and 0.76 in 36 to 43, and a middle tile takes 49.26 us, as with twelve across alone. The single edit of the end stays the best.

## Why the prediction was right, and where not

**The period** was forecast as 49.5 and is 49.69 in the mean. The loads were near, in a middle tile PE 46.68 (forecast 46.9), VectorE 46.05 (46.0), ScalarE 37.36 (38), and VectorE's idle time is 3.5 us a tile in the mean, as forecast. The mean comes out near by some luck, for it is made of middle tiles of 48.68 and a tile 1 of 53.74 that the forecast did not set apart. The step that failed is the role of ScalarE: "ScalarE drops out as a holder: with summed and across units mixed, its longest stretch (positions 20 to 30, 69 pairs, 16.6 us) lies beside 17.5 us of VectorE's work." It does drop out of the chain (2.7%), but that is not where the time came from. With the 28 pairs put back it holds 41.9% of the chain again, in the same mixed order, and a tile costs 0.65 us more. Without the mixed order it holds 5.6% of the chain, with the light load, and a tile costs 2.94 us more. So the order decides through PE and VectorE, which then wait for each other at more places, and ScalarE's relief is a small term. The forecast's 2.2 us a tile came from comparing loads with a guess at the waits, and did not price the order.

**Transposes by 64 samples** were taken at 0.11 us a pair; a turn of 8 pairs takes 0.59, so 0.074. The halves overlap, as was argued. Of the 0.86 us that they save PE per tile against whole ones, 0.53 reach the period; the rest goes into PE's wait behind the second turn.

**The ring's slots.** That PE would wait behind a turn until VectorE frees a slot was foreseen, and the mechanism of rival 1 is in the trace: 1.59 us behind the second turn. It costs little in the mixed order. In tile 0's order PE waits there as well (1.50 us) and behind the turn of the sums (1.57), VectorE waits 5.5 us a tile at other places, and the kernel ran at 461.5, beyond rival 1's 449.6. Rival 3 is out: the longest wait of a weight load for ScalarE's copy of a turn is 0.9 us in the view of waits, and that of a product 0.7, against the 2 us per turn from which it decided.

**The start** was sized at -8.1 us (-6.7, and -1.4 for 20 of 31 units of tile 0 at the new period), against -5.7 measured. "Units 1 and 2 go with 12 gathers (20 us)" failed: this gather lands at 23.80, 6.32 us after its issue, in the midst of the kernel's own transfers, where the median in the page's table of DMA issues is 2.4. But to send the transfers later moved it to where it was expected and gave nothing, since the next gathers paid for it. Unit 11 was expected near 41 us and came at 44.71, later than unit 7 before (41.37 [rows 8]), and most of that is the lower clock between 36 and 43 us. The run with the other order at the end has the same start, the same idle time of 1.65 us at the same place, and a granted clock of 1.00 behind it:

```profile
36.15 1.16 PE L449 MATMUL y<-xt,k_sb 64*128 64x128 f32 x16 [1.65 <-DVE prod L657]
```

```profile
42.58 1.22 DVE L636 TENSOR_TENSOR prod_t<-y,xt 128x1024 f32<-128x1024 f32 x1
```

```profile
36.00:43.00 7.00, 5.59 (x62) 4.10 (x64) 7.00 (x9) 5.57 (x44) 5.18 (x6) 1.00 0.72 239
```

There unit 11 is at VectorE at 42.58, 2.1 us earlier, and the first copy out of `acc` starts at 71.2, -7.8 against before. Of the whole gain of the start the finer turns are 2.7 us or more; the rest was not taken apart.

**The tail** was forecast at -3.0 and is -0.4 in the profiled execution. "ScalarE should end 1 us behind VectorE, not 2.9" was not the term that decided: PE stood idle 2.03 us ahead of the 256 sums' transpose, then the clock fell, and the products behind it became the last to arrive. With the same order and idle time but the clock at 1.00 the end takes 12.8 us in place of 14.4, so 1.6 of the missing 2.6 us are the clock. Filling the idle time gives another 1.1. The forecast had priced neither, and which execution keeps its clock was chance as far as these runs show.

**The last output** was under-sized: -4.5 forecast, -6.3 measured. The landing of a gather (2.5 us) was too high a bound for a row of 512 bytes: 0.8 us are left of the wait. The old kernel with this edit alone shows the same 6.3.

The sum hides errors of both signs: the start was forecast 2.4 us too good (-8.1 against -5.7), the periods 1.3 (-15.4 against -14.1), the tail 2.6, the output 1.8 the other way. 2.4 + 1.3 + 2.6 - 1.8 = 4.5, the distance from the sum of 432.8 to the profiled 437.3. About 3.7 us of it (2.1 in the start, 1.6 at the end) are the lower clock of this one execution.

**What stays open:** which part of the mixed order brings the 2.94 us of a middle tile. "Within" is 0.86 of it, and `l1` in two separate places shows how bursts of PE's work count (1.17), but the sequence of the kinds, ScalarE's shares and the places of the folds were changed together and not run apart. Tile 0's order alternates kinds too, but begins with four summed units. Nor was the mixed order run in the kernel before, so how the 1.86 us between the old tile (50.54) and the new (48.68) split between order, ring and dense layers is not shown. With "within" alone moved there, the old kernel lost 1.5 us a tile, at a lower clock.

## What to carry over

When several engines have nearly the same load and pass work through a short ring, the order can weigh more than the loads: here 2.94 us a tile, against 0.65 for 6.5 us of ScalarE's load. Price the queue in front of each burst. A saving on an engine that then waits for a slot is only partly a saving (0.53 of 0.86 us here), so look for the wait behind it first. To size such small effects, compare one middle tile at the same granted clock, and not totals. At the end of a kernel, give the matrix engine the work that is ready before it waits for the work that isn't: an idle gap costs up to its own length, and in some executions the clock too.

## What was new about the hardware

**Loads side by side.** A transpose of 64 samples loads its weights in the same time as one of 128, yet the halves pass faster. These are the weight loads of the changed kernel and of the run with whole transposes (busy us and mean ns of one in the middle column):

```profile
L430 PEld LDWEIGHTS y<-ident,x 64*128 64x128 f32 x256 | 11.9, 143 | 26.8 <-issue 15.2 <-DMA x<-in_tbl_dram,ids_sb 11.5
```

```profile
L427 PEld LDWEIGHTS y<-ident,x 128*128 128x128 f32 x128 | 13.9, 145 | 28.5 <-issue 16.2 <-DMA x<-in_tbl_dram,ids_sb 10.6
```

It is 143 and 145 ns of one, by twice as many; both are longer than the 107 ns of the prediction's estimate. The Trainium skill (TensorE: Matmul & The Clock Gate, section "LDWEIGHTS (loading the stationary operand)") says that a load's time goes by its columns and not by its rows; by that rule, the trace agrees for a single load. But 16 loads with their products on alternating row halves pass in 0.59 us, 0.037 each, and 8 on all rows in 1.02, 0.13 each. Two things differ there, the row halves and the columns streamed by a product (64 and 128). An across unit separates them: its records stream 128 columns on row halves and pass in 0.89 / 16 = 0.056 us each [rows 5]. So the time of one load does not give that of a run of them on alternating halves.

**The clock.** The same idle time did not have the same outcome. Behind 1.65 us at 36 us the granted clock was 0.55 over 7 us in the changed kernel's execution, and 1.00 in that of the run with another order at the end, whose program is the same up to there. Behind 2.03 us at the end it was 0.71 over 5.8 us in the one and 1.00 in the run with later transfers. In the tile from 222.4 to 272 it stayed at 1.00 with an idle time of 1.59. What decides is not shown. What it cost is: 2.1 us at the start and 1.6 at the end.

**Single values.** A transfer of 256 values from two columns of 128 partitions, each value by itself, kept SP waiting 7.1 us [rows 10]; the same 256 values as one row kept it waiting 0.8 us, and so did the 128 values of the changed kernel's last row.
